# The order of the local layers' work, drawn up with the mean of two sets of durations

## What was changed

New numbers in the tables of the order.

Many of the numbers are replaced, and with them the order on each engine changes in places; the stages, their operations and their semaphores stay. The rule for the banks also stays, so a projection may take the other bank where projections changed places. Examples, in the order of TensorE: q of tile 0 now stands ahead of k of tile 0; k of tile 2 and the transposes of k of tile 0 now stand ahead of load 2; in the last group the second share of the up projection now stands ahead of the down projection of the group before. On VectorE: the copy of load 1 now stands ahead of the rotation of k of tile 0, the rotation of k of tile 2 ahead of that of q, both maxima of tile 0 follow each other behind these, and the output addition of group 4 stands behind the products (hidden) of group 5.

```diff
 TILE_AT = dict(
-    q=(0.83, 7.47, 12.79, 20.34, 26.50, 51.53, 73.32, 78.55, 93.09, 100.09),
-    k=(-0.11, 9.43, 12.65, 24.55, 31.84, 55.65, 75.98, 82.56, 93.95, 103.54),
-    v=(6.65, 10.56, 14.37, 26.23, 38.50, 58.54, 77.85, 86.12, 97.77, 102.48),
+    q=(-0.67, 7.47, 12.91, 20.34, 26.50, 51.53, 73.32, 78.95, 92.49, 100.09),
+    k=(0.19, 7.93, 10.50, 22.05, 31.44, 55.05, 75.48, 82.32, 94.76, 103.54),
+    v=(6.65, 9.86, 14.07, 25.83, 38.50, 58.54, 77.85, 86.12, 97.77, 103.25),
...
-    rot_q=(2.46, 8.77, 15.68, 23.45, 32.99, 53.97, 75.96, 82.43, 97.18, 101.29),
-    rot_k=(4.18, 10.70, 17.75, 24.93, 37.31, 55.78, 77.56, 84.83, 98.70, 109.76),
+    rot_q=(-2.90, 8.77, 16.60, 23.75, 32.19, 53.98, 75.96, 83.59, 96.38, 101.29),
+    rot_k=(2.58, 10.30, 14.75, 24.83, 36.51, 55.08, 76.56, 84.83, 98.10, 110.16),
...
-    qT=(11.12, 24.25, 29.71, 41.44, 50.34, 63.99, 85.99, 90.76, 110.32, 113.93),
-    kT=(13.51, 15.66, 27.25, 43.83, 51.79, 61.45, 82.80, 91.34, 107.41, 114.00),
+    qT=(9.92, 20.43, 31.21, 41.74, 50.04, 62.49, 85.69, 90.86, 109.52, 113.63),
+    kT=(10.80, 15.96, 27.75, 43.53, 52.63, 61.45, 82.20, 91.34, 106.21, 114.00),
...
 HALF_AT = dict(
-    maximum=((17.60, 18.77), (26.47, 27.27), (34.71, 35.83), ...
+    maximum=((18.55, 18.56), (25.42, 26.32), (34.41, 35.83), ...
...
 GROUP_AT = dict(
...
-    down=(49.73, 71.31, 90.63, 111.04, 133.25, 140.91),
-    r_out=(50.31, 72.25, 90.61, 110.13, 135.59, 145.35))
+    down=(48.73, 71.31, 90.63, 111.90, 133.25, 137.81),
+    r_out=(47.31, 72.25, 91.41, 113.43, 141.29, 149.85))
 
 SHARE_AT = dict(
-    up=(..., (123.61, 125.79, 131.55), (132.38, 134.04, 134.51)),
+    up=(..., (123.61, 125.79, 129.45), (132.38, 132.95, 134.81)),
...
-    hidden=(..., (123.62, 127.44, 135.01), (135.98, 139.83, 140.08)))
+    hidden=(..., (126.62, 128.44, 132.91), (133.68, 136.83, 137.38)))
 
 LOAD_AT = dict(
-    load=(-11.12, 4.55, 11.50, 50.62, 71.61, 91.16),
-    load_out=(0.81, 3.69, 15.37, 49.45, 73.14, 91.30),
-    load_shift=(-6.79, 4.19, 16.30, 50.49, 72.57, 93.24))
+    load=(-12.62, 6.45, 11.10, 50.62, 71.61, 91.16),
+    load_out=(1.11, 4.49, 16.00, 50.95, 73.14, 91.70),
+    load_shift=(-8.29, 2.28, 18.64, 50.49, 72.57, 93.24))
 
 ROWS_AT = dict(
-    rows=(-4.60, 6.40),
-    raw=(1.50, 6.20))
+    rows=(-4.60, 3.80),
+    raw=(1.50, 5.40))
 
 SHIFT_AT = dict(
-    shift=(7.60, 9.90),
-    shift_add=(7.90, 11.80))
+    shift=(7.60, 8.90),
+    shift_add=(7.10, 11.50))
```

More of the change, by code:

```diff
@@ L920 @@
 TILE_AT = dict(
-    q=(0.83, 7.47, 12.79, 20.34, 26.50, 51.53, 73.32, 78.55, 93.09, 100.09),
-    k=(-0.11, 9.43, 12.65, 24.55, 31.84, 55.65, 75.98, 82.56, 93.95, 103.54),
-    v=(6.65, 10.56, 14.37, 26.23, 38.50, 58.54, 77.85, 86.12, 97.77, 102.48),
-    q_out=(1.70, 6.64, 15.99, 24.71, 29.43, 54.00, 73.79, 80.20, 97.60, 101.07),
-    k_out=(3.57, 8.23, 14.58, 25.40, 32.62, 54.05, 74.57, 83.40, 98.89, 109.53),
-    v_out=(4.92, 11.83, 19.66, 27.85, 40.99, 64.71, 78.52, 89.32, 99.24, 110.14),
@@ L945 @@
-    proj=(34.44, 40.77, 48.29, 64.87, 71.54, 82.32, 111.10, 112.08, 125.56, 127.53),
-    x_out=(34.76, 44.25, 49.47, 69.25, 72.92, 84.60, 113.08, 113.38, 124.54, 129.41),
-    gate_x=(36.46, 36.70, 42.29, 72.37, 77.42, 91.71, 115.89, 116.94, 125.66, 126.43))
-HALF_AT = dict(
[L950 to L955, removed]
@@ L957 @@
-GROUP_AT = dict(
[L958 to L966, removed]
-    down=(49.73, 71.31, 90.63, 111.04, 133.25, 140.91),
-    r_out=(50.31, 72.25, 90.61, 110.13, 135.59, 145.35))
+    q=(-0.67, 7.47, 12.91, 20.34, 26.50, 51.53, 73.32, 78.95, 92.49, 100.09),
@@ new lines @@
+    k=(0.19, 7.93, 10.50, 22.05, 31.44, 55.05, 75.48, 82.32, 94.76, 103.54),
+    v=(6.65, 9.86, 14.07, 25.83, 38.50, 58.54, 77.85, 86.12, 97.77, 103.25),
+    q_out=(1.70, 6.94, 15.99, 20.81, 27.63, 53.70, 73.79, 80.60, 96.20, 101.07),
+    k_out=(3.57, 8.23, 14.58, 25.81, 31.92, 54.85, 74.57, 83.70, 97.09, 109.43),
+    v_out=(4.92, 11.83, 19.96, 27.85, 40.99, 67.71, 78.52, 89.02, 102.27, 109.13),
+    rot_q=(-2.90, 8.77, 16.60, 23.75, 32.19, 53.98, 75.96, 83.59, 96.38, 101.29),
+    rot_k=(2.58, 10.30, 14.75, 24.83, 36.51, 55.08, 76.56, 84.83, 98.10, 110.16),
@@ new lines @@
+    sin_q=(-14.54, 14.16, 24.62, 33.66, 42.60, 55.13, 75.32, 84.14, 96.98, 103.81),
+    sin_k=(4.83, 10.44, 13.86, 34.27, 47.92, 57.67, 78.20, 85.41, 97.85, 107.96),
+    add_q=(7.01, 18.95, 29.70, 33.97, 44.78, 57.36, 79.67, 84.88, 98.23, 107.46),
+    add_k=(8.12, 16.84, 25.69, 38.57, 48.27, 58.58, 79.86, 90.29, 100.54, 110.37),
+    sum_k=(7.07, 12.79, 16.86, 26.02, 38.56, 57.08, 79.08, 87.52, 100.66, 110.53),
+    rnorm=(8.02, 13.82, 19.04, 27.23, 38.22, 58.99, 79.43, 86.05, 104.20, 113.22),
@@ new lines @@
+    newton=(8.33, 13.63, 22.16, 28.76, 40.03, 61.83, 81.44, 88.36, 104.64, 112.83),
+    norm_q=(9.33, 22.89, 30.27, 34.99, 44.83, 64.28, 81.58, 88.11, 106.95, 110.17),
+    norm_k=(13.31, 18.63, 27.21, 42.87, 51.74, 62.43, 83.09, 92.99, 105.50, 113.99),
+    qT=(9.92, 20.43, 31.21, 41.74, 50.04, 62.49, 85.69, 90.86, 109.52, 113.63),
+    kT=(10.80, 15.96, 27.75, 43.53, 52.63, 61.45, 82.20, 91.34, 106.21, 114.00),
+    qT_out=(10.63, 25.80, 29.94, 40.88, 52.38, 65.33, 85.86, 90.50, 110.42, 115.99),
@@ new lines @@
+    kT_out=(13.95, 20.11, 29.99, 45.17, 53.83, 64.87, 84.33, 93.48, 108.15, 115.84),
+    score=(13.66, 26.22, 31.73, 45.53, 55.71, 64.64, 87.93, 95.72, 111.10, 116.86),
+    weigh=(26.25, 35.97, 45.23, 59.85, 71.02, 79.01, 102.15, 108.34, 120.58, 125.78),
+    o_out=(34.14, 39.13, 47.21, 62.06, 71.03, 81.39, 104.84, 113.61, 128.01, 130.89),
+    proj=(34.44, 39.98, 47.29, 62.59, 71.54, 82.33, 110.32, 113.58, 125.56, 127.93),
+    x_out=(35.06, 44.55, 49.77, 68.95, 72.92, 84.60, 112.78, 113.88, 125.94, 127.84),
@@ new lines @@
+    gate_x=(30.86, 37.10, 44.59, 70.07, 76.42, 92.21, 121.29, 121.30, 125.36, 126.73))
+HALF_AT = dict(
+    maximum=((18.55, 18.56), (25.42, 26.32), (34.41, 35.83), (45.46, 46.91), (56.48, 57.09), (66.85, 68.82), (89.84, 90.56), (96.60, 97.20), (112.93, 113.87), (119.47, 119.48)),
+    exp=((17.32, 17.89), (26.70, 29.60), (34.33, 34.34), (48.21, 48.51), (58.47, 60.79), (68.17, 73.12), (89.96, 94.08), (100.27, 100.28), (114.35, 118.17), (120.48, 121.16)),
+    divide=((19.43, 22.28), (29.38, 31.84), (37.78, 41.12), (48.62, 52.88), (60.22, 60.72), (69.37, 72.70), (93.23, 94.56), (98.88, 100.24), (114.34, 115.88), (120.43, 123.23)),
+    share=((23.98, 23.99), (33.08, 33.96), (38.78, 38.79), (51.80, 57.26), (59.52, 64.50), (67.98, 73.21), (94.53, 96.27), (102.70, 105.58), (110.94, 122.59), (123.03, 123.83)),
+    turn=((20.73, 25.72), (29.61, 34.01), (39.97, 43.26), (54.41, 58.92), (59.87, 62.89), (72.43, 76.06), (97.52, 100.07), (103.04, 104.38), (118.46, 118.73), (120.59, 125.53)),
+    turn_out=((22.97, 24.82), (33.54, 34.72), (43.17, 45.12), (53.97, 57.38), (63.52, 65.85), (72.77, 79.18), (97.86, 100.13), (104.28, 106.68), (119.62, 121.47), (123.32, 124.47)))
@@ new lines @@
+GROUP_AT = dict(
+    turn_x=(38.07, 50.71, 75.04, 91.99, 113.93, 128.53),
+    turn_x_out=(36.85, 52.64, 74.18, 94.42, 116.79, 133.40),
+    turn_x_shift=(36.53, 51.44, 73.57, 93.73, 114.38, 129.26),
+    mean=(39.66, 52.62, 76.93, 94.75, 116.33, 128.92),
+    cen=(39.78, 52.89, 76.48, 95.03, 116.70, 131.36),
+    cen2=(38.39, 54.13, 75.73, 98.48, 118.85, 134.01),
+    var=(39.87, 57.60, 78.01, 96.45, 118.59, 132.27),
+    rstd=(39.20, 56.10, 78.21, 99.18, 121.13, 135.60),
+    hn=(43.32, 57.91, 79.88, 98.95, 122.84, 131.38),
+    down=(48.73, 71.31, 90.63, 111.90, 133.25, 137.81),
+    r_out=(47.31, 72.25, 91.41, 113.43, 141.29, 149.85))
@@ L970 @@
 SHARE_AT = dict(
-    up=((42.39, 48.05), (60.04, 63.62, 69.67), (81.50, 85.44, 87.58), (102.11, 104.38), (123.61, 125.79, 131.55), (132.38, 134.04, 134.51)),
-    gelu=((45.64, 55.75), (61.84, 67.48, 74.27), (82.37, 84.61, 96.58), (106.97, 107.38), (129.57, 131.04, 132.15), (137.54, 140.71, 142.71)),
-    hidden=((45.99, 47.21), (63.04, 66.38, 68.75), (80.10, 88.00, 89.16), (102.31, 108.24), (123.62, 127.44, 135.01), (135.98, 139.83, 140.08)))
+    up=((43.39, 45.95), (59.05, 62.12, 69.67), (81.50, 85.44, 87.58), (102.11, 104.39), (123.61, 125.79, 129.45), (132.38, 132.95, 134.81)),
@@ L975 @@
+    gelu=((45.64, 61.75), (61.84, 67.18, 75.77), (81.57, 85.42, 93.58), (104.83, 109.98), (129.57, 131.04, 132.15), (137.54, 139.91, 148.71)),
+    hidden=((39.69, 45.81), (60.94, 65.78, 67.85), (81.40, 85.00, 89.26), (96.31, 108.24), (126.62, 128.44, 132.91), (133.68, 136.83, 137.38)))
 LOAD_AT = dict(
-    load=(-11.12, 4.55, 11.50, 50.62, 71.61, 91.16),
-    load_out=(0.81, 3.69, 15.37, 49.45, 73.14, 91.30),
-    load_shift=(-6.79, 4.19, 16.30, 50.49, 72.57, 93.24))
+    load=(-12.62, 6.45, 11.10, 50.62, 71.61, 91.16),
```

## The computation

```python
h = layernorm(x) * (1 + ca) + sa
x = x + ga * latent_attention(h)           # 8 heads over 1024 tokens
h = layernorm(x) * (1 + cb) + sb
y = h
for l in range(2):                         # the local layers
    q, k, v = split(shift_token(y) @ wqkv[l])          # 8 heads of 64
    q, k = rotary(l2norm(q) * qs), rotary(l2norm(k) * ks)
    y = y + local_attention(q, k, v) @ wo[l]           # windows of 64, look back one
    f = layernorm(shift_token(y)) * lg + lb
    a, g = split(f @ w1[l] + b1[l])
    y = y + (a * gelu(g)) @ w2[l] + b2[l]
x = x + gb * y
```

## Where the time went without the edit

| what | value |
|---|---|
| median of 3 timed runs | 276.99 us (276.37 to 281.72) |
| the profiled execution's own time | 275.31 us |
| span of its slowest core | 273.5 us |
| spans of the 8 cores | 271.2 to 273.5 us |
| TensorE matmul busy | 243.9 us (89%) |
| VectorE busy | 189.9 us (69%) |
| GpSimd busy | 172.6 us (63%) |
| ScalarE busy | 169.0 us (62%) |
| mean granted TensorE clock, slowest core | 0.988 |

### One profiled run, no edit

One profiled execution on the slowest core, in us unless ns is written; L12 is line 12 of the kernel. 1 busy time (PEld: TensorE's weight loads), 2 busy tenths in 40 slices (PEclk: granted clock), 3 DMA queues, 4 the chain that ended last, 5 costly groups with the idle time before them and its releaser, 6 DMA issues.

```text
span 273.5 us, 6899 instructions; the slowest of 8 cores (271.2 to 273.5 us)
## 1 busy us (share of the span) xinstructions
PE 243.9 (89%) x2577; PEld 164.3 (60%) x2577; DVE 189.9 (69%) x406; ACT 169.0 (62%) x455; POOL 172.6 (63%) x186
## 2 busy tenths in 40 slices
PE   8999999999999999859978887887989898978993
PEld 8776554544554555727745466656847554756873
DVE  3748788989898874696596676594588676656322
ACT  2374566774675765044536876768758779766750
POOL 8003899999999986052597688486178587655200
PEclk9999999999999999998998999999999999999999
DMA  7797000000000000001100110100101101200001
GB/s 174 189 312 266 4 0 2 4 0 2 2 2 0 4 2 2 2 1 38 38 2 0 42 38 4 40 2 6 34 1 38 41 4 26 53 6 2 0 2 38
DMA packets 4256, 9.77 MB, mean 36 GB/s; under 512 B 880, under 2 KB 1808, under 8 KB 3968
## 3 DMA queue, kind: packets, MB, share of 16 engines
q1 hardware_dynamic: 4224, 9.33, 12.5%
HBM read 6.41 MB, written 0.29 MB: 25 GB/s over the span
## 4 chain that ended last, share of the span: by engine, by line
PE 62%; ACT 11%; DVE 11%; issue 7%; POOL 5%; DMA 1%; ACTq 0%; DVEq 0%; POOLq 0%
PE bank_a L1167 8%; PE bank_s L581 6%; PE bank_o L592 6%; PE bank_s L582 5%; POOL sums L912 4%; PE pair L544 4%; ACT local_probs L1338 3%; PE bank_f L1256 3%; PE bank_ol L1220 3%; PE bank_p L121 3%; PE bank_sc L1197 3%; PE bank_f L1266 2%; PE bank_p L1206 2%; PE bank_t L1182 2%; PE bank_a L1229 2%
## 5 line engine op out<-in xcount | busy, mean ns | idle before, releaser
L705 ACT ACTIVATE probs<-bank_s 128x464 f32<-128x464 f32 x80 | 41.4, 556 | 24.5 <-PE bank_s L582 23.2
L759 DVE TENSOR_REDUCE neg_max<-pair 116x1 f16<-116x1024 f32 x40 | 47.5, 1223 | 7.3 <-PE pair L545 6.9
L1510 POOL TENSOR_TENSOR local_rot_sin<-local_qk,rope_l 128x256 f32<-128x256 f32 x40 | 29.4, 761 | 19.4 <-ACT local_qk L1307 19.4
L912 POOL TENSOR_TENSOR sums<-sums,probs 128x580 f32<-128x580 f32 x25 | 35.4, 1417 | 3.6
L1338 ACT ACTIVATE local_probs<-bank_sc,local_neg_max 128x128 f32<-128x128 f32 x80 | 28.2, 369 | 14.5 <-DVE local_neg_max L1431 14.5
L1167 PE MATMUL bank_a<-ffn,rows_hT 128*128 128x512 f32 x60 | 33.0, 644 | 4.3 <-DVE local_rot L1395 3.0
L1525 POOL TENSOR_TENSOR local_probs<-local_probs,local_rsum 128x512 f32<-128x512 f32 x20 | 21.4, 1070 | 23.0 <-DVE local_rsum L1436 23.0
L581 PE MATMUL bank_s<-q,k 128*128 128x116 f16 (+1 forms) x128 | 30.8, 290 | 0.2 <-ACT probs L705 0.2
L582 PE MATMUL bank_s<-q,k 128*128 128x116 f16 (+1 forms) x128 | 30.7, 286 | 0.0
L1516 POOL TENSOR_TENSOR local_rot<-local_rot,local_rot_sin 128x512 f32<-128x512 f32 x20 | 25.3, 1275 | 0.7 <-DVE local_rot L1395 0.3
L912 POOL TENSOR_TENSOR sums<-probs 128x580 f32<-128x580 f32 x16 | 22.8, 1423 | 1.9 <-POOL sums L912 0.3
(11 more groups left out here) (212 smaller groups left out, 579.3 us busy)
## 6 DMA issues: line engine op xcount, KB each, us to landing
ffn<-in_ffn SPq DMA_DIRECT2D x2, 1668.0 KB, 17.2
v_mix<-v_now SPq DMA_DIRECT2D x20, 128.0 KB, 2.3
mla_vo<-in_mla_vo SPq DMA_DIRECT2D x1, 644.0 KB, 7.4
rope<-in_rope SPq DMA_DIRECT2D x1, 640.0 KB, 19.5
early<-in_early SPq DMA_DIRECT2D x1, 322.0 KB, 3.9
x<-in_x_own SPq DMA_DIRECT2D x1, 320.0 KB, 3.5
mla_qk<-in_mla_qk SPq DMA_DIRECT2D x1, 260.0 KB, 5.9
wmod<-in_wmod SPq DMA_DIRECT2D x1, 256.0 KB, 6.0
```

What stands on the lines that cost most here:

```text
L705: act.activation(out, of, ACT.Exp).then_inc(exp_done, 1)
L759: dve.tensor_reduce(neg_max[0:T, u % 2, t:t + 1], pair.data[0:T, :], AX.X, ALU.max, negate=True).then_inc(pair.free, 1)
L912: pool.tensor_tensor(sums[:, u % 2, n, :], before, probs[:, t, :], ALU.add).then_inc(sum_step, 1)
L1510: pool.tensor_tensor(rot_sin[:, t.two, i, :, to], qk[:, t.two, i, :, of], g.rope_l[:, t.l, t.t:t.t + 1, 2 + i, to].to_broadcast([P, LH, ha ...
```

## A guess before measuring

TensorE, busy 123.09 of 146.00 us from 128 us on, was taken as the fullest engine, with only waits able to change. The opening's 1.8 us off 276.99, all else about 0, gave 275.2 us, range 272.3 to 277.7.

## On the chip

The edit saved 1.7% of the run time.

With the new order the kernel takes 271.51 us (median of 4 runs, 271.13 to 271.91), against 276.68 us before in 4 runs beside it. The ratio is 0.9834, 95% interval 0.9802 to 0.9865: 1.7% faster, outside the predicted range. The profiled execution took 271.13 us.

The account below looks back on a forecast made before the run.

Parts of the forecast that it names:

- the opening: Start of the local layers, tiles 0 to 2: edits there win 1 to 3 us, of which TensorE keeps perhaps 1.8.
- the swaps in the middle: Small swaps between opening and tail: they shift waits of some tenths both ways, counted 0, give or take 1.5 us.
- TensorE's idle of 23 us: From 128 us to the end: TensorE's remaining idle, about 23 us, is what any order can win back or lose.
- The swap of q and k of tile 0: Opening: with q first, v of tile 0 takes the bank freed at 120.46 instead of waiting until 121.80, about 1.3 us.
- The maxima of tile 0 side by side: Opening, behind the rotations of tile 2: first maximum some 1.2 us earlier, second up to 3 us.
- The tail: Last feed-forward group: its third share still waits for its bank until the gelu activations are through; 0.1 us at most.
- The opposite way: Middle swaps put a long GpSimd step ahead of one TensorE awaits, once per layer: opening gain lost plus 1.5 us, 278.5 us.

## Afterwards

### Why the prediction was wrong

Predicted were 275.2 us: all of the gain (1.8 us) from the opening, nothing, give or take 1.5 us, from the swaps in the middle, and 0.1 us at most from the last feed-forward group. Measured were 271.51 against 276.68 us. In what follows, "at equal clock" compares single cores whose TensorE clock stayed at 2.4 GHz, with each stage counted from the start of the local layers on its core.

**The main cause.** The gain is TensorE's waits taken away in three separate places, each of which alone makes the kernel faster. With only the first part of the order (numbers below 19) as in the new one the kernel took 273.25 against 275.57 us; with only two VectorE steps moved in the middle of the first layer, 273.94; with only the late part as in the new one (tiles 7 to 9 of the second layer), 274.81. By their ratios (each to its own runs of the kernel before) that is 1.0, 0.7 and 0.5%, in sum 2.2%, against 1.7% for the change as a whole. At equal clock it is 1.8, 1.7 and 1.6 us by the traces, in sum 5.1, against 4.8 us for the whole. The whole has less because one step of it, told below, costs 1.4 us in the opening; with this step put back the lead is 6.2 us.

**That only waits would change, and that TensorE's idle of 23 us is what an order can win: right in sum.** The busy times of the engines stayed and the idle of TensorE after 128 us went from 22.9 to 17.8 us. The first half missed that a changed order also puts other instructions side by side: two VectorE steps in the opening took 0.9 us longer each, and both cost the opening a part of its gain (below).

**The step that failed: "the small swaps in the middle shift waits of some tenths both ways; I count 0, give or take 1.5 us".** This one term carries the miss: all that lies between the opening and the last group was counted at 0, and it measured 4.0 us. Of the 4.8 us at equal clock, the lead at the score of tile 1 was 0.7; 1.9 came from there to the normalised rows of the first feed-forward group, 0.3 from there to the score of tile 7, and 1.8 up to the score of tile 9. The swaps there were not alike, and one kind is worth far more than some tenths: a VectorE step whose inputs are ready, standing behind a copy whose input TensorE has still to make, while TensorE itself waits for the first. The rotation of k of tile 4 and the normalisation of k of tile 3 were such steps, and moving these two alone gave 1.8 us by the ratio of the timed runs and 1.7 at equal clock. The row was to be had beforehand: in the kernel before, the matmul of v of tile 4 shows an idle time of 1.20 us, and 0.14 us with the two steps moved. The swaps in tiles 7 to 9 are settled for a third only: with the normalisation of k of tile 9 ahead of such a copy, and three other late steps moved, 0.5 us was kept to the end. Which of the others make the rest stays open.

**The swap of q and k of tile 0, counted at 1.3 us: wrong size.** The bank was indeed freed by the first rotation and no longer the second. But v of tile 0 started 0.55 us earlier and not 1.3, as the first rotation itself came 0.66 us later. And with the swap and the copy of load 1 moved and the rest of the opening as before, the projection of k of tile 1 came 0.1 us earlier at the upper clock. ScalarE's copy of q comes sooner, GpSimd starts sooner, and VectorE's pair of operations ahead of the rotation, which read two tiles in SBUF, then takes 1.52 in place of 0.62 us beside it. The Trainium skill says the same ("SBUF — State Buffer", "Who interferes with whom"): a VectorE instruction with two SBUF inputs contends with a GpSimd instruction that reads SBUF, and the second to issue blocks. The rows agree: where GpSimd started 0.1 us ahead, the pair took 1.52 us, and where VectorE started first, 0.62 us.

**The maxima of tile 0 side by side, the first 1.2 us and the second up to 3 us sooner: right for the second, wrong for the first, and halved by another swap.** With the opening alone, at equal clock, the second maximum came 2.7 us earlier and the first 0.1 us later. In the changed kernel the second came 1.3 us earlier and the first 1.4 us later, since sum_k of tile 2, an operation on 16 columns, had moved ahead of the maxima. It took 1.35 us there, from 137.58 to 138.93, and ended with the two GpSimd additions beside it (136.39 to 138.90); after the maxima in the kernel before it took 0.4. With this one number put back the traces show all that follows 1.4 us sooner, and the kernel took 269.88 us. That the opening was worth 1.8 us is right of the opening alone, and by luck: the swap of q and k, counted at 1.3, gave 0.1, and the rest of the opening, where the second maximum came 2.7 us sooner, gave 1.7 us; the maxima were not moved by themselves. Inside the change the opening gave 0.7 us at the score of tile 1.

**The tail, the last feed-forward group, gives nothing: right.** From the score of tile 9 to the last addition the kernels take 25.3 and 25.2 us. The late gain of 1.8 us was made just ahead of it, in tiles 7 to 9. The down projection moved there was not enough for it: alone it left the time as it was, 275.39 against 275.57 us, because its lead at the score of tile 8 was gone at the next stage.

**The opposite way, a long GpSimd step put ahead of one that TensorE awaits: did not happen.** The lead only grew along the layers (0.7 us at the score of tile 1, 2.9 at that of tile 7, 4.7 at that of tile 9). The nearest relative was a loss on VectorE beside GpSimd: the 1.35 us of sum_k.

### What to carry to other kernels

When an order is redrawn, look for ready steps that stand behind a step with a late input, on the engines that feed the busiest one, and price each by the idle time of the row that waits; count them one by one before calling the many swaps zero. A lead is only worth what the next join of two chains lets through: in two of the runs with a few late steps moved, leads of 0.6 and 0.9 us were gone one or two stages later. A small VectorE operation can last until a long GpSimd one beside it ends (1.35 us instead of 0.4 here), so its place in the order matters more than its size.

### What the runs showed of the hardware that was not expected

- A VectorE TENSOR_SCALAR of 128x16 took from 0.15 to 1.35 us in one trace (ten instances, median 0.23). The longest ended within 0.03 us of the second of two GpSimd additions; it was issued during the first, and the second started 0.04 us behind it. By the rule of "Who interferes with whom" in the Trainium skill's "SBUF — State Buffer", tensor_scalar can enter a mode that takes the port pair shared with GpSimd, and the later of the two blocks until the other ends. The trace agrees that the later one waits, and here the wait went on through the second addition.
- By the traces, cores of one kernel with the same history of the granted clock agree within 0.3 us over the 150 us of the local layers; a fall of it to 1.2 GHz delays all that follows by 0.7 to 1.7 us. In the profiled execution of the kernel before every core had at least one such fall between 120 and 146 us; in that of the changed kernel five of eight had none in the local layers. It is not so in every execution: in others of the kernel before, single cores had a mean clock of 1.00. Two such falls on one core account for 2.7 of the 3.5 us between spans of 265.8 and 269.3 us in one execution.
- With two TensorE steps near the end moved (and the first steps of the opening), such a fall stood where the kernel before has none: with the transposes of q of tile 9 moved ahead, waits of 0.38 and 0.92 us became one of 1.35 us ahead of the transposes of k, and the clock fell to 1.2 GHz soon behind it on five of eight cores, at a cost of 1.5 us. The other three had the same wait and no fall, so that the wait is the cause is not shown.
